# Self-attention of a 16-head layer: the four heads of a unit moved to four row groups of TensorE, with part of the score products in fp32

### What is the reference?

```python
NH = 16
HD = H // NH                      # 8
SCALE = HD ** (-0.5)
# gate and sum of the two experts' outputs ahead of it
out = jnp.sum(gate[..., None] * y[topi, pos_c], axis=1)
x = x + jnp.tanh(g_ffn[0]) * out
...
nx = _ln(x, g_ln1, b_ln1)
q = _heads(nx @ W_sq + b_sq, B)   # (2, 16, 512, 8)
k = _heads(nx @ W_sk + b_sk, B)
v = _heads(nx @ W_sv + b_sv, B)
s = jnp.einsum('bhqd,bhkd->bhqk', q, k) * SCALE
p = jax.nn.softmax(s, axis=-1)
so = _merge(jnp.einsum('bhqk,bhkd->bhqd', p, v), B) @ W_so + b_so
```

### Which lines change?

Heads are regrouped: unit g takes the heads g, g+4, g+8, g+12, whose rows in q and k lie in the four groups of 32 partitions, so that one mask serves all four heads of a unit (two masks where four were, for units 0 and 1).
The 28 row tiles ahead become 14 pairs of fp32 products over 32 rows each, in two row groups and two PSUM banks, with one reduction of VectorE over both banks. Ten pairs go ahead of the loop, three in step 0 and one in step 1; step 0 has no other row tile, step 1 four, steps 2 to 5 five each, the later ones four.
The scores of steps 0 and 1 are fp32 products over row groups that need no packed data. In steps 0, 1 and 4 the maxima are subtracted by 16 products of 48 rows by 128 columns that accumulate in the scores' PSUM banks. The maxima are split in parts ahead of the transpose, and one DMA moves the three rows where three did.
Ahead of this, half of the eight tiles of gating (x2) goes from DVE to POOL, the middle cast of each split goes from POOL to ACT, and the queries are stored once, with their three copies made as they are read back.

```diff
+LEAD_GROUPS = LEAD // 4
+DIRECT_STEPS = 2
+BY_ROWS = (0, 1, 4)
...
-        qmask = [r1(at, 512) for at in (16384, 16896, 23552, 24064)]
-        krest = r1(19456, 512)
+        krest = R0[:, 0:512]
+        qmask = [R0[:, 512 + 512 * u:1024 + 512 * u] for u in range(2)]
...
-        mneg = sb("mneg", [MU, P])
-        mparts = R0[0:MU, 4096:4096 + UNITS * 3 * P // 2].bitcast(BF16).rearrange("p (u i c) -> p u i c", u=UNITS, i=3)
+        mrest = sb("mrest", [P, MU])
+        mparts = sb("mparts", [P, 3, MU], BF16)
+        mrows = R0[0:3 * MU, 4096:4096 + UNITS * P // 2].bitcast(BF16).rearrange("p (u q) -> p u q", u=UNITS)
+        row_of = sb("row_of", [3 * MU, MU], BF16)
...
-        q_d = nc.dram_tensor("q_d", (B, HG, 3, 3, 32, SEQ), BF16).ap()
-        k_d = nc.dram_tensor("k_d", (B, HG, 3, 32, SEQ), BF16).ap()
+        q_d = nc.dram_tensor("q_d", (B, 3, HD, HG, 4, SEQ), BF16).ap()
+        k_d = nc.dram_tensor("k_d", (B, 3, HD, HG, 4, SEQ), BF16).ap()
...
+        tiles_of = [0, 4, 5, 5, 5, 5] + [4] * (TB * UNITS - 5)
+        first_tile = [min(LEAD + sum(tiles_of[:st]), MU * UNITS) for st in range(TB * UNITS + 2)]
+        max_step = {2: 1}
+        for u in range(2, UNITS):
+            max_step[TB * (u - 1) + 1] = u
...
+            def store_parts(b, packed, parts):
+                for g in range(HG):
+                    sp.dma_start(packed[b].rearrange("i d j g t -> g (d j) i t")[g],
+                                 parts[32 * g:32 * g + 32, :, b * SEQ:(b + 1) * SEQ]).then_inc(part_wr[b], 16)
...
+                sp.dma_start(K9[0:KQ, b, heads, :].rearrange("r h t -> r (h t)"),
+                             k_d[b, :, :, hg].rearrange("i d g t -> (i d) (g t)").unsqueeze(0).to_broadcast(
+                                 [3, 3 * HD, 4 * SEQ])).then_inc(ld_qk[hg], 16)
+                for i in range(3):
+                    sp.dma_start(Q9[24 * i:24 * i + 24, b, heads, :].rearrange("r h t -> r (h t)"),
+                                 q_d[b, i, :, hg].rearrange("d g t -> d (g t)").unsqueeze(0).to_broadcast(
+                                     [3, HD, 4 * SEQ])).then_inc(ld_qk[hg], 16)
...
+            sp.wait_ge(parts_ready, 1)
+            store_parts(0, k_d, kparts)
+            sp.wait_ge(parts_ready, 2)
+            store_parts(0, q_d, qparts)
+            sp.wait_ge(x2_ready, TB)
+            sp.wait_ge(x2_pool, 2 * TB)
             load_packed(0, 1)
-            store_queries(0, 2)
-            store_queries(0, 3)
+            load_max(0)
             load_packed(0, 0)
             load_packed(0, 2)
...
+            for t in range(TB, T):
+                pool.wait_ge(ld_slots[t // 2], 32)
+                for k in range(2):
+                    me.link(g.tensor_scalar(got0[:, t, k, :], got0[:, t, k, :], gate[0][:, k, t:t + 1], None, ALU.mult))
+                    ins = g.tensor_tensor(x2[:, t, :] if k else x1[:, t, :], got0[:, t, k, :], x1[:, t, :], ALU.add)
...
+            def split_maxima(u):
+                pool.wait_ge(s1_max, maxima_through(MU * (u + 1) - 1))
+                if u:
+                    pool.wait_ge(max_tp, u)
+                me.link(g.tensor_copy(mparts[:, 0, :], mcol[:, u, :]))
+                me.link(g.tensor_tensor(mrest[:, :], mcol[:, u, :], mparts[:, 0, :], ALU.subtract))
+                me.link(g.tensor_copy(mparts[:, 1, :], mrest[:, :]))
+                g.tensor_tensor(mparts[:, 2, :], mrest[:, :], mparts[:, 1, :], ALU.subtract).then_inc(max_parts, 1)
...
+            first_rest_of(kf, krest, kparts, 0, K_0)
+            first_rest_of(qf, qf[:, 0:SEQ], qparts, 0, Q_0)
+            third_part(krest, kparts, 0, 1).then_inc(parts_ready, 1)
+            third_part(qf[:, 0:SEQ], qparts, 0, 2).then_inc(parts_ready, 1)
+            value_bias(0, V_0)
+            first_rest_of(kf, kf[:, SEQ:N], kparts, 1, K_1)
+            first_rest_of(qf, qf[:, SEQ:N], qparts, 1, Q_1)
+            third_part(kf[:, SEQ:N], kparts, 1, 3).then_inc(parts_ready, 1)
+            split_maxima(0)
+            third_part(qf[:, SEQ:N], qparts, 1, 4).then_inc(parts_ready, 1)
+            value_bias(1, V_1)
+            for u in range(1, UNITS):
...
+                s.activation(mrows[:, u, :], ps[0:3 * MU, at, 0:P], ACT.Copy, scale=-1.0).then_inc(max_neg, 1)
...
+            std_of(2, 2, [1])
             evac_projection(0, 0)
-            std_of(2, 2, [1])
-            evac_masked(0)
+            act.wait_ge(vc_ready, 4)
             evac_projection(0, 1)
-            for h in range(1, 4):
-                evac_masked(h)
-            negate_max(0)
+            cast_rest(krest, kparts, 0, 1)
             evac_xT(2, V_LN1, [1])
+            cast_rest(qf[:, 0:SEQ], qparts, 0, 2)
+            s.activation(qmask[1], bank(2), ACT.Identity, bias=hmask[:, 1, 1:2], scale=hmask[:, 0, 1:2]).then_inc(qk_ready, 1)
+            evac_values(0)
             evac_projection(1, 0)
             evac_projection(1, 1)
-            act.wait_ge(v_mm, 2)
-            s.copy(vaug[:, TB:T, :, 0:HD], bank(0).rearrange("p (t h d) -> p t h d", t=TB, h=NH)).then_inc(qk_ready, 1)
+            cast_rest(kf[:, SEQ:N], kparts, 1, 3)
+            evac_values(1)
+            s.activation(tmp8[0:1, 0:1], ident[0:1, 0:1], ACT.Exp)
+            cast_rest(qf[:, SEQ:N], qparts, 1, 4)
+            negate_max(0, 0)
...
+            for t in range(TB):
...
+            dve.wait_ge(x2_ready, TB)
+            stats(x2, 2, 0, again=True)
+            scale_of(x2, xn, 2, 0, again=True)
+            dve.wait_ge(x2_pool, 2 * TB)
+            stats(x2, 2, 1, again=True)
+            scale_of(x2, xn, 2, 1, again=True)
+            dve.wait_ge(qk_mm, 2)
+            dve.wait_ge(vc_ready, 3)
+            v.tensor_scalar(qmask[0], bank(2), hmask[:, 0, 0:1], hmask[:, 1, 0:1], ALU.mult, ALU.add).then_inc(vc_ready, 1)
+            def lead_row_max(k):
+                q, pair = k // 2, k % 2
+                u, t = q // TB, q % TB
+                dve.wait_ge(s1_mm, k + 1)
+                v.tensor_reduce(mcol[:, u, :].rearrange("p (h t) -> p h t", t=TB)[:, 2 * pair:2 * pair + 2, t],
+                                ps[:, 4 + 2 * pair:6 + 2 * pair, :], AX.X, ALU.max).then_inc(s1_max, 1)
...
-            def first_row_tile(r):
-                h, t = r // 4, r % 4
-                pe.wait_ge(qk_ready, masked[h])
-                ring_free("row", r)
-                m.matmul(bank(ring_bank("row", r)), qmask[h][:, t * P:(t + 1) * P], kf[:, 0:SEQ],
-                         start=True, stop=True).then_inc(s1_mm, 1)
-            def max_transpose(u):
-                pe.wait_ge(s1_max, MU * (u + 1))
-                ring_free("max", u)
-                tp(ps[0:MU, ring_bank("max", u), 0:P], mcol[:, u, :], P).then_inc(max_tp, 1)
+            def lead_tiles(k):
+                q, pair = k // 2, k % 2
+                u, t = q // TB, q % TB
+                if k >= 2:
+                    pe.wait_ge(s1_max, k - 1)
+                for h in (2 * pair, 2 * pair + 1):
+                    rows = slice(32 * h, 32 * h + 32)
+                    ins = m.matmul(bank(4 + h), qmask[u][rows, t * P:(t + 1) * P], kf[rows, 0:SEQ], start=True, stop=True)
+                ins.then_inc(s1_mm, 1)
+            def max_rows(u, at):
+                pe.wait_ge(max_parts, u + 1)
+                m.matmul(ps[0:3 * MU, at, 0:P], mparts[:, :, :].rearrange("p i c -> p (i c)"), ident[:, :].bitcast(BF16)[:, 1::2],
+                         start=True, stop=True).then_inc(max_tp, 1)
+            def direct_scores(kt):
+                if kt:
+                    pe.wait_ge(s2_exp, 2 * kt)
+                for h in range(4):
+                    rows = slice(32 * h, 32 * h + 32)
+                    m.matmul(bank(h), kf[rows, kt * P:(kt + 1) * P], qmask[0][rows, :], start=True, stop=False)
+            def less_max(u, pair):
+                pe.wait_ge(max_neg, u + 1)
+                for h in (2 * pair, 2 * pair + 1):
+                    for t in range(TB):
+                        ins = m.matmul(ps[:, h, t * P:(t + 1) * P], row_of[:, TB * h + t:TB * h + t + 1].to_broadcast([3 * MU, P]),
+                                       mrows[:, u, :], start=False, stop=(t == TB - 1))
+                ins.then_inc(s2_mm, 1)
             def score_pair(idx):
                 st, pair = idx // 2, idx % 2
                 u, kt = st // TB, st % TB
                 b = u // HG
+                by_rows = st in BY_ROWS
+                depth = KQ if by_rows else KM
                 if idx >= 2:
                     pe.wait_ge(s2_exp, idx - 1)
                 for j in range(2):
                     h = 4 * (u % HG) + 2 * pair + j
-                    ins = m.matmul(bank(2 * (idx % 2) + j), K9[0:KM, b, h, kt * P:(kt + 1) * P], Q9[0:KM, b, h, :],
-                                   start=True, stop=True)
-                ins.then_inc(s2_mm, 1)
+                    ins = m.matmul(bank(2 * (idx % 2) + j), K9[0:depth, b, h, kt * P:(kt + 1) * P], Q9[0:depth, b, h, :],
```

(238 more changed lines are left out.)

63 lines of the change are left out of this document (23 added, 40 removed).

### What does the profiler show before the change?

One profiled execution on the slowest core, in us unless ns is written; L12 is line 12 of the kernel. 1 busy time (PEld: TensorE's weight loads), 2 busy tenths in 40 slices (PEclk: granted clock), 3 DMA queues, 4 the chain that ended last, 5 costly groups with the idle time before them and its releaser, 6 DMA issues.

```text
span 422.2 us, 7074 instructions
## 1 busy us (share of the span) xinstructions
PE 374.8 (89%) x2658; PEld 214.9 (51%) x2658; DVE 265.5 (63%) x682; ACT 204.3 (48%) x326; POOL 119.6 (28%) x160
## 2 busy tenths in 40 slices
PE   7799899899898899999998899986997899889960
PEld 2577548794344223232322576553575424577960
DVE  5536772232889888988833787536369666874427
ACT  4231512320324676776688497663825444655300
POOL 4210178753233537001110000020000056562351
PEclk9999599999999999999999999999999999899995
DMA  5499711414066564000000000002999877331242
GB/s 117 117 112 290 256 50 43 133 43 124 10 142 190 138 170 113 2 3 1 4 1 2 0 2 0 2 0 88 383 326 292 264 237 235 123 106 39 54 98 53
DMA packets 35877, 46.03 MB, mean 109 GB/s; under 512 B 4778, under 2 KB 21682, under 8 KB 35844
## 3 DMA queue, kind: packets, MB, share of 16 engines
q1 hardware_dynamic: 33156, 38.57, 32.7%
q0 software_dynamic: 2688, 7.02, 5.9%
HBM read 31.67 MB, written 13.78 MB: 108 GB/s over the span
## 4 chain that ended last, share of the span: by engine, by line
PE 44%; DVE 14%; DMA 9%; ACT 6%; issue 5%; POOL 3%; SPq 2%; DVEq 0%; POOLq 0%; ACTq 0%
PE ps L1743 7%; PE ps L1493 6%; PE ps L1729 6%; PE ps L1704 5%; PE ps L2042 4%; PE ps L2071 3%; PE ps L1848 2%; DMA R<-h_d,srow 2%; PE ps L1662 2%; PE ps L1857 2%; PE ps L1648 2%; DVE st L1027 1%; ACT R L843 1%; PE ps L1992 1%; DMA y_d<-R 1%
## 5 line engine op out<-in xcount | busy, mean ns | idle before, releaser
L1298 DVE TENSOR_REDUCE early<-ps 128x1 f32<-128x512 f32 x128 | 81.4, 685 | 9.9 <-PE ps L1704 6.6
L808 ACT ACTIVATE R<-ps 128x1024 f32<-128x1024 f32 x64 | 62.5, 1019 | 20.9 <-PE ps L1729 20.0
L1493 PE MATMUL ps<-ident,R 128*77 128x128 f32 (+1 forms) x216 | 33.0, 287 | 7.6 <-DVE R L1083 1.8
L1704 PE MATMUL ps<-R 72*128 72x512 bf16 x112 | 38.1, 381 | 0.9 <-DVE early L1298 0.8
L1493 PEld LDWEIGHTS ps<-ident,R 128*77 128x77 f32 (+1 forms) x216 | 24.8, 148 | 26.9 <-issue 9.9
L1729 PE MATMUL ps<-R 75*128 75x512 bf16 x128 | 37.4, 379 | 1.1 <-DMA R<-R 1.0
L652 POOL DMA_INDIRECT R<-h_d,srow x16 | 16.8, 1048 | 70.8 <-DMA h_d<-ff 63.9
L1743 PE MATMUL ps<-R,vaug 128*9 128x512 f32 x256 | 33.5, 595 | 0.6 <-ACT R L808 0.6
L1497 PE MATMUL ps<-early,ones_b 128*128 128x512 bf16 (+1 forms) x102 | 27.6, 418 | 1.6 <-POOL ident L524 1.6
L1704 PEld LDWEIGHTS ps<-R 72*128 72x128 bf16 x112 | 10.8, 96 | 31.5 <-DVE early L1298 20.9
L569 POOL DMA_INDIRECT disp_d<-R,srow x16 | 16.3, 1018 | 30.8 <-DVE srow L1203 26.2
(11 more groups left out here) (341 smaller groups left out, 729.9 us busy)
## 6 DMA issues: line engine op xcount, KB each, us to landing
R<-in_L_ffn_W_dram SPq DMA_DIRECT2D x1, 6144.0 KB, 19.6
h_d<-R SPq DMA_DIRECT2D x12, 256.0 KB, 3.4
q_d<-R SPq DMA_DIRECT2D x24, 96.0 KB, 1.9
R<-k_d SPq DMA_DIRECT2D x24, 96.0 KB
R<-q_d SPq DMA_DIRECT2D x8, 288.0 KB
R<-in_L_ffn_w_dram SPq DMA_DIRECT2D x1, 2048.0 KB, 18.1
h_d<-ff SPq DMA_DIRECT2D x6, 256.0 KB, 2.8
disp_d<-R SPq DMA_DIRECT2D x1, 1032.0 KB, 13.4
```

Of the source, the lines that this page charges most:

```text
L808: s.activation(probs[idx % 4], ps[:, 2 * (idx % 2):2 * (idx % 2) + 2, :].rearrange("p b t -> p (b t)"), ACT.Exp, scale=QK_SCALE).then_inc( ...
L1298: v.tensor_reduce(mcol[:, u, col:col + 1], bank(ring_bank("row", n)), AX.X, ALU.max).then_inc(s1_max, 1)
L1493: return m.transpose(dst, src, ident[0:k, 0:k])
L1704: m.matmul(bank(ring_bank("row", n)), Q9[0:KQ, b, h, t * P:(t + 1) * P], K9[0:KQ, b, h, :], start=True, stop=True).then_inc(s1_mm, 1)
```

### What were the times without the change?

| | |
|---|---|
| device time, median of 3 | 426.26 us (425.38 to 430.41) |
| span of the profiled execution (its own device time was not recorded) | 422.2 us |
| PE busy | 374.8 us, 89% of the span |
| DVE busy | 265.5 us, 63% |
| ACT busy | 204.3 us, 48% |
| POOL busy | 119.6 us, 28% |
| mean granted TensorE clock | 0.972 of full speed |

### What did the forecast say?

TensorE was taken to bound the loop at about 2.8 us a step, VectorE close behind. Starting step 0 8 us earlier, with about half given back, left a net gain of about 4.5 us: 421.7 us, range 416.5 to 427.

### Did it help?

Run time went up by 6.5%.

The changed kernel takes 457.22 us (median of 4; 453.74 to 461.14) against 428.05 us for the kernel before in the same runs: ratio 1.065, interval 1.056 to 1.075. It was forecast 1% faster and is 6.5% slower. Medians here are of all executions, ratios leave disturbed ones out, so the two need not agree to the last tenth, and the traced execution of the changed kernel was such a one, the slowest of its four (461.14 us).

A forecast was written before the change was run, and what follows sets the result against it.

The forecast's parts named there:

- That step: Loop from 144 us on: bound by TensorE at about 2.8 us a step, work unchanged, so gain only from starting earlier.
- the sum: Whole kernel: step 0 starts 8 us sooner, about half is given back, net gain about 4.5 us.
- The earlier start: Opening: step 0 needs only unit 0's maxima, no packed data, and starts near 130.5 us instead of 138.65, 8 us sooner.
- The first pair of row tiles: Opening: put at 116.5 us, as the mask waits for VectorE's statistics of both batches.
- the eighth maximum: Opening, ahead of step 0: put at about 127.5 us.
- splitting, transposing and negating: Opening, between the last maximum needed and step 0: put at 2.5 to 3 us.
- The price inside the loop: Steps 0 to 5: about half the gain lost to extra products and moved row tiles, less 3.09 us of stalled reductions.
- The 16 subtracting products: In three steps, 16 extra products of 128 columns cost some 0.86 us each time, 2.6 us in all.
- Its sum: VectorE in the early steps: 5 reductions of pairs and 24 of tiles, about 21 us from 133 us on.
- The strongest counter-case: Paired fp32 products don't overlap: 1.7 us a pair instead of 0.86, time 430 us; no separate chance given.
- The reduction over two banks: VectorE, row-tile pairs: one reduction over 1024 columns should take about 1.25 us.

### Why was the prediction wrong?

**Main cause: the packed loads ran on three of sixteen DMA engines.** The prediction said that the loop behind its first steps keeps its work, so that only an earlier start could bring a gain, and it put no price on the loads, whose bytes are the same. That step failed. The change writes each load as one DMA with an outer dimension of 3 for the copies. While they run, the DMA share is 0.19 and the rate 79 GB/s; before it was 0.82 and 187 GB/s. A unit's 576 KB then takes 7.5 us (576 x 1024 bytes at 79 GB/s) instead of 3.2 us, and the small transfer of the maxima stands in line behind two or three units' loads. TensorE waited for packed rows until 154.8 us and for the maxima until 186.3 and 201.6 us; the loop grew from 91.4 to 127.1 us. With the loads alone written as DMAs of 24 and 8 rows the changed kernel fell from 457.2 to 436.2 us (ratio to the kernel before 1.016); with the three-fold form alone put into the kernel before, that kernel took 456.9 us (ratio 1.066). The two together show the cause from both sides. By the Trainium skill, "DMA: Bandwidth & Descriptors", section "Rules for kernel authors", a leading zero-stride dimension of c copies confines the DMA to at most c engines; the measured share of 0.19 agrees with 3 of 16. The diff showed the new shape of the loads, and the sum passed over it.

**The clock.** Behind the waits, and in the changed kernel already from 140 us on, TensorE ran at 1.2 GHz: pairs of score products took 0.85 instead of 0.43 us. Of the 35.7 us by which the loop grew, TensorE stood still for transfers only 7.1 us; 8 us are the price inside the loop (below), and the rest, some 20 us by subtraction, is work done at the slow clock. Up to the second landing the clock is a follower. With idle products that held it at 2.4 GHz to 150 us, TensorE stood still for the first two transfers 13.1 us instead of 5.6 us and went on at 153.6 and 185.0 us, within 1.5 us of the same moments; the time was 457.5 us. Behind the last landing the changed kernel ran another 10 us at 1.2 GHz, and what the slow clock cost there was not separated. With the loads spread it stayed at 2.4 GHz through the loop in the profiled execution.

**The earlier start: right in kind, 8 us forecast, 3.4 us measured.** Step 0 was put at 130.5 us and came at 135.25 us. The first pair of row tiles, forecast at 116.5 us, came at 119.85 us; from there to the eighth maximum it took 12.9 us instead of 11 us; splitting, transposing and negating took 2.5 us, as forecast. The forecast had the mask of the first queries wait for the statistics of both batches, but left these where they were. They now wait for GpSimd, which gates four tiles in sixteen chained operations of 0.60 and 0.45 us: the second batch's statistics begin 12.0 us after the first gating instead of 8.75 us, at 114.7 instead of 112.35 us. That is 2.4 us of the delay; the other 1 us is the way from there to the first pair, which took 5.1 us. With this gating back on VectorE and the loads spread they begin 9.0 us after it, pairs started at 117.3 us and step 0 at 132.5 us, and the ratio was 1.002.

**The price inside the loop: named, sized too small.** The forecast let half of the gain go, about 3.5 us, nearly all of it in the first six steps. Measured with the loads spread, the loop lasts 99.4 us instead of 91.4 us, so 8 us. In steps 0 and 1, 5.5 us are lost (from the start of step 0 to the values' product in step 2: 12.65 us with the gating back on VectorE, 7.16 us before). The 16 subtracting products of step 0 take 1.00 us instead of the 0.86 us that were put for them. VectorE sits idle for 2.74 us in step 0 and 1.24 us in step 1, where it waits for pairs, and TensorE in turn waits 1.32 us and 0.24 us for reductions of 1.24 us, because the next tiles need the banks that they free. The forecast added up VectorE's work as if it never waited. Its sum also has a slip: 5 reductions of pairs at 1.25 us and 24 of tiles at 0.685 us are 22.7 us and not 21; with the four pairs that the change has in the loop they are 21.4 us. So even without the loads' cost no gain was left: the ratio was 1.002 at best.

**The strongest counter-case, that products in pairs don't overlap, did not occur.** It put a pair at 1.7 us. One pair of 32-row fp32 tiles of 512 columns took 1.08 us, and two pairs in four row groups took 1.08 us together; 16 whole ones took 14.0 us before, 0.875 us each. The forecast's 0.86 us was too low for a pair alone and too high for two at once. The Trainium skill, "TensorE: Matmul & The Clock Gate", section "Part 3: Packing small matmuls — row/col tiling", says that products in separate row groups run at once; the trace agrees. The reduction over two banks was forecast at 1.25 us and took 1.22 us.

### What carries over to other kernels?

- Read the outermost dimension of every DMA that a diff touches, on both sides, as carefully as its bytes; a DMA share that stands still at a simple fraction of sixteen (0.19 for three) is the sign in a trace. Fewer and larger DMAs can be slower: here a unit's loads as four DMAs took 21 us more in the kernel's time than as twelve.
- When a clock is low next to waits, test both separately. Fill TensorE's gaps with idle products once and remove the waits once; here only the second paid.
- Moving work ahead of a loop pays only as far as what it waits for. Follow who frees each buffer, step by step, instead of adding up each engine's work.

### What did the hardware show that was not expected?

- Loads of the same bytes at 79 GB/s and at 187 GB/s, by how they are cut into DMAs alone.
- The clock fell to 1.2 GHz at 140 us, ahead of the first wait for a load, after TensorE had been busy 0.68 of 2 us; in the kernel with spread loads it stayed at 2.4 GHz behind the same 0.68 of 2 us (140 to 142 us). What decides between the two was not tried.
- A 12 KB transfer of the maxima took 7.6 to 12.6 us behind queued loads of three engines.
